# Expert stages unrolled, with tokens gathered ahead and the second matrices on chip

**Profiler page.** One profiled execution on the slowest core, in us unless ns is written; L12 is line 12 of the kernel. 1 busy time (PEld: TensorE's weight loads), 2 busy tenths in 40 slices (PEclk: granted clock), 3 DMA queues, 4 the chain that ended last, 5 costly groups with the idle time before them and its releaser, 6 DMA issues.

```text
span 969.4 us, 22377 instructions
## 1 busy us (share of the span) xinstructions
PE 748.9 (77%) x8869; PEld 503.0 (52%) x8869; DVE 546.5 (56%) x1244; ACT 408.3 (42%) x980; POOL 284.8 (29%) x305
## 2 busy tenths in 40 slices
PE   4829999999999999999999544670588984268850
PEld 3405666665566656666666343660454563268750
DVE  5706666667656676666666772113667568624322
ACT  3606555655555565555654313430223231033320
POOL 0013332322233233332331005526042420033215
PEclk9959999999999999999999856875689896579995
DMA  8430033010410104002000115771000000079843
GB/s 298 59 40 1 2 52 50 2 23 2 74 28 2 23 6 82 15 9 76 2 2 2 22 44 149 224 170 50 3 1 2 0 1 25 21 246 285 272 139 81
DMA packets 36613, 62.72 MB, mean 65 GB/s; under 512 B 8816, under 2 KB 24432, under 8 KB 36400
## 3 DMA queue, kind: packets, MB, share of 16 engines
q1 hardware_dynamic: 25632, 51.33, 19.6%
q0 software_dynamic: 2688, 5.51, 3.3%
q10 hardware_dynamic: 8208, 4.66, 1.6%
HBM read 52.83 MB, written 8.65 MB: 63 GB/s over the span
## 4 chain that ended last, share of the span: by engine, by line
PE 66%; DMA 13%; DVE 11%; POOL 4%; issue 3%; ACT 1%; SPq 1%; ACTq 0%; POOLq 0%; DVEq 0%
PE banks L1178 15%; PE banks L1237 14%; PE banks L1244 9%; DMA ring<-in_experts_dram 7%; PE banks L1279 6%; PE banks L1295 6%; DMA q<-query_halves 3%; POOL x_norm L492 3%; PE banks L1389 2%; PE banks L1465 2%; PE banks L1495 2%; PE banks L1211 2%; PE banks L1486 2%; PE banks L1400 1%; PE banks L1386 1%
## 5 line engine op out<-in xcount | busy, mean ns | idle before, releaser
L1041 ACT ACTIVATE probs<-banks,neg_max 128x512 f32<-128x512 f32 x256 | 176.1, 688 | 211.7 <-DVE neg_max L649 211.1
L649 DVE TENSOR_REDUCE neg_max<-banks 128x1 f32<-128x512 f32 x256 | 175.7, 686 | 116.0 <-PE banks L1244 115.7
L1237 PE MATMUL banks<-rel_k,q2st 128*128 128x512 f16 x512 | 156.3, 387 | 24.2 <-POOL q2st L447 22.4
L443 POOL TENSOR_TENSOR qst<-q,cst_h 128x512 f16<-128x512 f16 x64 | 66.5, 1039 | 302.7 <-PE banks L1244 297.4
L1178 PEld LDWEIGHTS banks<-cst,probs 128*128 128x128 f32 x1024 | 128.1, 141 | 49.6 <-issue 0.6
L1178 PE MATMUL banks<-cst,probs 128*128 128x128 f32 x1024 | 153.8, 273 | 0.0
L644 DVE COPY ring<-banks 128x512 f32<-128x512 f32 x128 | 88.4, 690 | 61.3 <-PE banks L1178 59.9
L1244 PE MATMUL banks<-k,qst 128*32 128x512 f16 x1024 | 102.8, 391 | 0.0
L1279 PE MATMUL banks<-ring,rel_v 128*16 128x128 f32 x2048 | 100.3, 273 | 0.3 <-DVE ring L644 0.3
L447 POOL TENSOR_TENSOR q2st<-q,cst_h 128x512 f16<-128x512 f16 x64 | 88.0, 1375 | 35.6 <-DMA q<-query_halves 35.6
L1048 ACT COPY ring<-banks 128x512 f32<-128x512 f32 x128 | 74.0, 578 | 2.6 <-PE banks L1178 1.5
(11 more groups left out here) (196 smaller groups left out, 1019.5 us busy)
## 6 DMA issues: line engine op xcount, KB each, us to landing
ring<-in_experts_dram SPq DMA_DIRECT2D x23, 836.0 KB, 5.9
ring<-in_experts_dram SPq DMA_DIRECT2D x29, 321.0 KB, 3.9
q<-query_halves SPq DMA_DIRECT2D x64, 128.0 KB
rel_v<-in_rel_v_dram SPq DMA_DIRECT2D x1, 3584.0 KB, 17.2
results_by_expert<-k ACTq DMA_DIRECT2D x52, 64.0 KB, 3.7
tokens<-x_norm SPq DMA_DIRECT2D x8, 256.0 KB, 2.2
q<-in_x_dram SPq DMA_DIRECT2D x4, 256.0 KB, 5.0
query_halves<-q SPq DMA_DIRECT2D x8, 128.0 KB, 2.1
```

Source lines behind the costliest of these rows:

```text
L443: pool.tensor_tensor(qst[:, u], bc(q4[:, lb % 2].rearrange("p b q l -> p (b q) l")[:, :, lanes].unsqueeze(3), shape), bc(m_h4.unsqueeze(1) ...
L649: dve.tensor_reduce(neg_max[:, n % 3:n % 3 + 1], scores_bank(n), AX.X, ALU.max, negate=True).then_inc(max_ready, 1)
L1041: act.activation(probs[:, n % 3, :], scores_bank(n), ACT.Exp, bias=neg_max[:, n % 3:n % 3 + 1], accum_out=row_sum[:, b, g:g + 1]).then_inc ...
L1237: pe.matmul(scores_bank(n), q2st[:, u, HQ * b:HQ * b + HQ].rearrange("p q l h -> p (q l h)"), rel_k[:, half, XW - L - QG * g:XW - QG * g], ...
```

**Timings so far.**

| | us |
|---|---|
| median of 3 runs (lowest, highest) | 978.35 (972.42, 1028.11) |
| profiled execution's own time / its span | 971.27 / 969.4 |
| first expert stage, first hidden product to the end of the last result product | 593.01 to 655.07 |
| last result product to the last of the 16 result gathers landed | to 680.3 |
| second expert stage, the same two points | 855.75 to 938.83 |
| last result gather landed / end of the span | 963.8 / 969.4 |

**Reference program.**

```python
# layer 0: E = 14 experts, hidden width F = 256
assignments = argmax(x @ router_w)            # and a weight per token from the softmax
hid = gelu(x @ w1[e] + b1[e])                 # 128 -> 256
y = (hid @ w2[e] + b2[e]) * weight            # 256 -> 128
# layer 1: E = 8 experts, hidden width F = 512
a, g = split(x @ w1[e] + b1[e])               # 128 -> 2 x 512
y = (a * sigmoid(g)) @ w2[e] + b2[e]          # 512 -> 128
x = x + gate * y
```

**Patch.** The loops of both expert stages are written out, so that tile numbers, slots and semaphore counts are constants. The second matrices and the output biases of all experts are loaded once per stage, before the tiles, and stay on chip; TensorE and VectorE read the tile's expert number into a register and address them by it. Only the first matrix and its bias are loaded per tile, into 10 slots (first stage) or 8 (second). Every tile has its own token buffer; GpSimd gathers with the column of the index table itself, up to 8 gathers in flight. Results have 8 buffers instead of 4, stored by ScalarE as before. In the first stage VectorE, not ScalarE, copies the transposed tile. In the second stage each of a tile's four gate operations waits for its own sigmoid instead of all four; as before, they stand ahead of the bias addition of the tile before.

```diff
 
 T0 = NT + E0 - 1
 T1 = NT + E1 - 1
-UT = 4
+XS = 8
+YS = 8
...
         r_one = in_k4(2304, 128).bitcast(F16).rearrange("p (c e) -> p c e", e=EP)
-        x_row = in_k4(2432, 512).rearrange("p (u d) -> p u d", u=UT)
-        y_row = in_k4(2944, 512).rearrange("p (u d) -> p u d", u=UT)
+        y_row = in_k4(2432, YS * D).rearrange("p (u d) -> p u d", u=YS)
...
-        widths = [(E, f1, F, f1 // P, f1 + F + f1 // P + D) for E, f1, F in ((E0, F0, F0), (E1, 2 * F1, F1))]
-        expert = [big[:, 0:UT * w[4]].rearrange("p (u w) -> p u w", u=UT) for w in widths]
+        nbias = (F0 // P, 2 * F1 // P)
+        widths = (F0 + nbias[0], 2 * F1 + nbias[1])
+        expert = [ring[:, 0:SLOTS[n] * widths[n]].rearrange("p (u w) -> p u w", u=SLOTS[n]) for n in range(2)]
...
+        def stays(buf, lo, E, w):
+            return buf[:, lo:lo + E * w].rearrange("p (e w) -> p e w", e=E)
+
+        w2_stay = (stays(ring, SLOTS[0] * widths[0], E0, F0), stays(later, 0, E1, F1))
+        b2_stay = (stays(ring, SLOTS[0] * widths[0] + E0 * F0, E0, D), stays(ring, SLOTS[1] * widths[1], E1, D))
+        x_row = [later[:, lo:lo + T * D].rearrange("p (j d) -> p j d", d=D) for lo, T in ((2048, T0), (4096, T1))]
...
+            e, f1 = expert[n], (F0, 2 * F1)[n]
+            return e[:, :, 0:f1], w2_stay[n], e[:, :, f1:f1 + nbias[n]], b2_stay[n]
...
+        def uses(ring, n, j):
+
+            u = j % ring[n]
+            return j // ring[n] + 1 + (len(range(u, T0, ring[0])) if n and u < ring[0] else 0)
...
-                def load(j, u, E=E, n=n):
-
-                    e = sp.value_load(t_e[0:1, cut(j)], min_val=0, max_val=E - 1)
-                    return expert[n][:, u, :], expert_rows[n][bass.ds(e, 1), :, :].rearrange("e p w -> p (e w)")
-
-                def refill(j, u, before=before, load=load):
-                    dst, src = load(j, u)
-                    sp.wait_ge(y_ready, before + j - UT + 1)
-                    sp.dma_start(dst, src).then_inc(s_tile[u], 16)
-
+                def load(j):
+
+                    e = sp.value_load(t_e[0:1, j:j + 1], min_val=0, max_val=E - 1)
+                    u = j % SLOTS[n]
+                    sp.dma_start(expert[n][:, u, :], expert_rows[n][bass.ds(e, 1), :, :].rearrange("e p w -> p (e w)")).then_inc(s_tile[u], 16)
+
+                if n:
+                    sp.wait_ge(at_turned, 1)
+                else:
+                    sp.wait_ge(rel_ready, NU)
+                    sp.wait_ge(val_ready, NU)
+                sp.dma_start(w2_stay[n].rearrange("p e w -> p (e w)"), t[f"w2_{n}"]).then_inc(s_w2, 16)
+                sp.dma_start(b2_stay[n].rearrange("p e w -> p (e w)"), t[f"b2_{n}"]).then_inc(s_b2, 16)
...
                 sp.wait_ge(r_tile, n + 1)
-                for u in range(UT):
-                    dst, src = load(u, u)
-                    sp.dma_start(dst, src).then_inc(s_tile[u], 16)
-                with sp.Fori(1, T // UT) as k:
-                    for u in range(UT):
-                        refill(k * UT + u, u)
-                for j in range(T // UT * UT, T):
-                    refill(j, j % UT)
+                for j in range(SLOTS[n]):
+                    load(j)
+                for j in range(SLOTS[n], T):
+                    sp.wait_ge(y_ready, before + j - SLOTS[n] + 1)
+                    load(j)
...
-                def index(j, u):
-
-                    known = isinstance(j, int)
-                    if not known or j >= 1:
-                        pool.wait_ge(s_idx, before + j)
-                    if not known or j >= UT:
-                        pool.wait_ge(x_turned, before + j - UT + 1)
-                    pool.tensor_copy(idx_cur[:, u:u + 1], tok_of[:, cut(j)]).then_inc(s_idx, 1)
-
-                def gather(u):
-                    pool.indirect_dma_start(out=x_row[:, u, :], out_offset=None, in_=x_rows,
-                                            in_offset=bass.IndirectOffsetOnAxis(ap=idx_cur[:, u:u + 1], axis=0)).then_inc(s_xrow[u], 16)
+                def gather(j):
+
+                    if j >= XS:
+                        pool.wait_ge(s_xrow[j % XS], 16 * uses((XS, XS), n, j - XS))
+                    pool.indirect_dma_start(out=x_row[n][:, j, :], out_offset=None, in_=x_rows,
+                                            in_offset=bass.IndirectOffsetOnAxis(ap=tok_of[:, j:j + 1], axis=0)).then_inc(s_xrow[j % XS], 16)
...
+                for j in range(T):
+                    gather(j)
+                for u in range(YS):
+                    pool.wait_ge(s_yrow[u], 16 * uses((YS, YS), n, T - 1 - (T - 1 - u) % YS))
...
-                def gate(j, u):
-
-                    dve.wait_ge(e_act, before + j + 1)
+                def ready(j):
+
+                    dve.wait_ge(x_turned, before + j + 1)
+                    dve.tensor_copy(xT[:, j % 2, :], W[4 + j % 2][:, 0:P]).then_inc(x_ready, 1)
+
+                def gate(j):
+
                     for f in range(F // P):
-                        ins = dve.scalar_tensor_tensor(hid[:, u % 2, f, :], W[2 * (u % 2)][:, P * f:P * f + P], b1[:, u, f:f + 1],
-                                                       hid[:, u % 2, f, :], ALU.add, ALU.mult)
+                        dve.wait_ge(e_act, T0 + F // P * j + f + 1)
+                        ins = dve.scalar_tensor_tensor(hid[:, j % 2, f, :], W[2 * (j % 2)][:, P * f:P * f + P],
+                                                       b1[:, j % SLOTS[n], f:f + 1], hid[:, j % 2, f, :], ALU.add, ALU.mult)
                     ins.then_inc(e_mul, 1)
 
-                def keep(j, u, stored):
+                def keep(j):
+
                     dve.wait_ge(e_done, before + j + 1)
-                    if stored is not None:
-                        dve.wait_ge(s_yrow[u], stored)
-                    dve.tensor_tensor(y_row[:, u, :], W[6 + u % 2][:, 0:P], b2[:, u, :], ALU.add).then_inc(y_ready, 1)
-
-                def tile(j, u, turn):
-                    if n and not (isinstance(j, int) and j == T - 1):
-                        gate(j + 1, (u + 1) % UT)
-                    keep(j, u, 16 * (turn + used(n, u)) if not isinstance(turn, int) or turn else None)
-
-                last = (T - 1) // UT
-                if n:
...
+                    if j >= YS:
+                        dve.wait_ge(s_yrow[j % YS], 16 * uses((YS, YS), n, j - YS))
+                    e = dve.value_load(t_e[0:1, j:j + 1], min_val=0, max_val=E - 1)
+                    dve.tensor_tensor(y_row[:, j % YS, :], W[6 + j % 2][:, 0:P], b2[:, cut(e), :].rearrange("p e d -> p (e d)"),
+                                      ALU.add).then_inc(y_ready, 1)
+
+                dve.wait_ge(r_tile, n + 1)
+                dve.wait_ge(s_b2, 16 * (n + 1))
+
+                if n == 0:
+                    ready(0)
+                for j in range(T + 1):
+                    if n == 0 and j + 1 < T:
+                        ready(j + 1)
+                    if n and j < T:
+                        gate(j)
+                    if j:
+                        keep(j - 1)
...
-                def ready(j, u):
+                def ready(j):
+
                     act.wait_ge(x_turned, before + j + 1)
-                    act.copy(xT[:, u % 2, :], W[4 + u % 2][:, 0:P]).then_inc(x_ready, 1)
-
-                def activate(j, u):
+                    act.copy(xT[:, j % 2, :], W[4 + j % 2][:, 0:P]).then_inc(x_ready, 1)
+
+                def activate(j):
+
                     act.wait_ge(e_hid, before + j + 1)
                     for f in range(F // P):
                         if n == 0:
-                            ins = act.activation(hid[:, u % 2, f, :], W[2 * (u % 2)][:, P * f:P * f + P], ACT.Gelu, bias=b1[:, u, f:f + 1])
+                            ins = act.activation(hid[:, j % 2, f, :], W[2 * (j % 2)][:, P * f:P * f + P], ACT.Gelu,
+                                                 bias=b1[:, j % SLOTS[n], f:f + 1])
                         else:
-                            ins = act.activation(hid[:, u % 2, f, :], W[2 * (u % 2) + 1][:, P * f:P * f + P], ACT.Sigmoid,
-                                                 bias=b1[:, u, F // P + f:F // P + f + 1])
-                    ins.then_inc(e_act, 1)
-
-                def store(j, u):
+                            act.activation(hid[:, j % 2, f, :], W[2 * (j % 2) + 1][:, P * f:P * f + P], ACT.Sigmoid,
+                                           bias=b1[:, j % SLOTS[n], F // P + f:F // P + f + 1]).then_inc(e_act, 1)
+                    if n == 0:
+                        ins.then_inc(e_act, 1)
+
+                def store(j):
+
                     act.wait_ge(y_ready, before + j + 1)
-                    act.dma_start(y_list[cut(j * P, P), :], y_row[:, u, :]).then_inc(s_yrow[u], 16)
...
+                    act.dma_start(y_list[j * P:j * P + P, :], y_row[:, j % YS, :]).then_inc(s_yrow[j % YS], 16)
+
+                if n:
+                    ready(0)
+                for j in range(T + 2):
+                    if n and j + 1 < T:
```

(87 more changed lines are left out.)

**Outcome.** Faster: a run takes 4.1% less time than it did.

| | us |
|---|---|
| after, median of 4 runs (lowest, highest) | 932.32 (928.6, 938.72) |
| before, the 4 runs beside them | 975.38 (967.29, 1028.11) |
| before, 19 and 7 runs beside the experiments | 971.51 and 973.69 |
| ratio after / before, 95% interval | 0.959 (0.950, 0.969) |
| profiled execution after: own time / span | 928.6 / 926.8 |

What follows compares the result with a forecast made beforehand. It took waiting, largely for weights, to bound the first stage and TensorE the second. Savings of 16 and 8 us, together 24 of 978.35, gave 954 us, set to 952 because the fastest earlier run took 972.42; range 936 to 970.

Steps and rivals of the forecast that it cites:

- The waits for weights go: Both expert stages: smaller loads and more slots remove TensorE's waits for expert weights, 14.9 us in the first, 11.2 in the second.
- The first stage, 1.6 us per tile, 16 us less: First expert stage: 29 tiles at 1.6 us instead of 2.14 us, 46 us in all, 16 us less.
- The second stage, 3.25 us per tile, 8 us less: Second expert stage: TensorE's 3.03 us plus a third of the register load, 3.25 us per tile, 75 us, 8 us less.
- The bound that the prediction gave it: Register load per tile on TensorE and VectorE: at most 0.6 us, from SyncE's 0.92 us per load with issue.
- The starts stay: Start of the stages: no gain, as first gathers share the queues with a burst of weight loads, 4.1 MB instead of 3.3.
- The sixteen result gathers at each end: End of each expert stage: these gathers, 1.24 us each, stay as they were.
- Nothing outside the stages: Rest of the kernel: nothing changed but where the tiles' data lie, so the gain must come from the two stages' tiles.
- The strongest counter-case: Both stages: register loads stop TensorE 0.6 us or more, code fetches, clock halves; lengths stay or grow 10 us, 985 us.

**Why the prediction was wrong.**

The kernel took 932.3 us; 952 us was predicted, with 936 to 970 us as the range. The direction was right and the gain too small: 26 us were forecast, some 40 us came (ratio 0.959).

**The main cause.** What bounded the first expert stage nearly from end to end, and the second for most of its length, was the turn of a weight slot. The addition of a tile's output bias frees the slot, the next load is issued and lands (in a median of 3.9 us for 321 KB), the hidden products of one tile and the result products of the one before run, and their addition frees the next slot. In the first stage this took 6.2 us, and four slots give three tiles per turn, so 2.1 us per tile; the stage's mean was 2.14 us. In the second stage one turn took 11.6 us, 3.9 us per tile, where the mean was 3.61 us. The change has 10 and 8 slots. The tiles of the two stages took, in us, each from one trace, and the whole kernel in the median (beside the two kernels with 945.6 and 944.7 us the kernel before took 973.7 us, beside the other experiments 971.5 us):

| slots, size of a load | first stage | second stage | kernel |
|---|---|---|---|
| four, whole experts (the kernel before) | 62.0 | 83.1 | 971.5 |
| four, whole experts, the rest of the change but nothing kept on chip | 66.8 | 77.9 | 968.5 |
| 10 and 5, whole experts, otherwise the same | 44.5 | 71.7 | 945.6 |
| four, first matrices alone | 61.7 | 73.3 | 961.2 |
| five, first matrices alone | 50.7 | 68.4 | 944.7 |
| 10 and 8, first matrices alone (the kernel after) | 43.4 | 67.7 | 932.3 |

So depth is worth 18 to 22 us in the first stage, which is all of its gain, and some 6 us in the second; in the medians of the whole kernel it is 23 to 29 us. Second matrices kept on chip, with the room for slots that they make, bring 1.1 and 4.0 us more, and 2.2 us at the two starts. The medians put 13 us on them (945.6 to 932.3 us), but the two traces had their first table of tiles 7.3 us apart, before any expert's products, so about half of the 13 us is not shown to be theirs. Writing out the loops alone gave nothing (972.6 against 971.5 us). What made the second stage 5.2 us shorter with whole experts in four slots (83.1 to 77.9 us) was not parted further, and it is little more than the 3.5 us by which writing out the loops alone moved a stage. The 4.8 us that the first stage lost there agree with a register load that the change puts behind SyncE's wait for the slot: 0.6 us more per turn, 0.2 us per tile, an estimate of 5 to 6 us for 29 tiles. No run put it back, so this stays an inference.

**The waits for weights go.** This held: 14.9 and 11.2 us of named waits went to none. The idle time that the page books before the weight loads of the same products, as "issue" (6.9 and 8.7 us) or as waiting for ScalarE's copy (7.6 and 5.4 us), is for the most part no further cost. It is the same pause in a second record: at 609.87 us the product waited 0.25 us for expert weights, and its weight load 0.46 us for "issue". TensorE's whole idle time in the stages fell from 17.6 to 4.3 us and from 13.7 to 0.8 us. The rest of the gain is busy time, 44.5 to 39.2 us in the first stage, where the granted clock rose from 0.81 to 0.91 as the waits went, and 69.4 to 66.9 us in the second, where it did not rise (0.98 and 0.96).

**The first stage, 1.6 us per tile, 16 us less.** It took 43.4 us, 1.50 us per tile, 18.6 us less: 1.29 us per tile from 596.7 to 614.8 us, close to the gathers' 1.25 us, and around 2 us or more for four of the last six, which waited for gathers that landed 5 to 9 us after their issue. In the 5 us from 615 us on the DMA engines were busy all the time (share 1.04) and moved only 129 GB/s, against 201 GB/s from 600 to 615 us; why stays open, as no run was made on it. A tile's nine products do not need the 1.26 us that the prediction had from busy time over count. In a stretch without gaps they start 0.11 us apart, and without register loads on TensorE and VectorE tiles followed at 1.00 to 1.07 us. With them five tiles took 1.29 us each at the end of the run with five slots, although all gathers had been issued some 10 us before. So in this stage the register loads are not hidden; on which of the two engines they show was not parted. Here it cost little, since the gathers came no faster and the last ones set the end: the run without these loads, 10 slots and whole experts, took 44.5 us.

**The second stage, 3.25 us per tile, 8 us less. This is the step that failed.** The prediction took 3.03 us, the distance of two tiles of before, for TensorE's own pace and added 0.22 us, a third of a register load. Both were wrong. That pair had a gap of some 0.2 us between the transposition and the first hidden product. The trace of before already held tiles without a gap, 2.79 us apart (862.74 to 865.53 us), and 25 products without a gap take 2.79 us after the change too, with a register load among them: here one per tile is hidden entirely. The bound that the prediction gave it, at most 0.6 us, held: three more per tile cost 74 us in all, 0.54 us each in the first stage, the effect of a clock that stayed at half included, and 0.26 us each in the second. The stage took 67.7 us, 15.4 us less: 7.3 us below the 75 us of the prediction, more than half of the gain that it missed in the stages.

**The starts stay.** They fell by 1.0 and 1.8 us, to 5.5 and 7.4 us from the table of tiles to the first hidden product; with whole experts in 10 and 5 slots they were 6.4 and 8.7 us, so the smaller loads shortened them. The sixteen result gathers at each end did stay at 22 us.

**Nothing outside the stages.** The change does nothing there, yet the two traces differ by 7.3 us outside them. 6.7 us arise in the first 65 us, where sixteen loads bring the queries back from DRAM. GpSimd's wait for them in the kernel before and in the kernel after:

```profile
POOL q2st L447 <- DMA q<-query_halves: 35.6, 1, 35.6
```

```profile
POOL q2st L450 <- DMA q<-query_halves: 29.5, 1, 29.5
```

GpSimd's first operation that needs them began at 65.2 us before and 58.5 us after, and between 59.7 and 64.6 us in the traces of the six experiments, whose code there is the same; this is the spread of single executions, not the change. Part of the distance to 952 us is the starting point: the prediction counted from 978 us, while many runs of before have their median at 971.5 us. The change itself is worth about 40 us. Tiles and starts show 36.8 us of it in the two traces; the few us that remain are within what single executions differ by.

**The strongest counter-case**, register loads that stop TensorE and a clock at half, did happen with four register loads per tile: the first stage ran at half clock throughout (0.50) and took 90.6 us. With one it did not: the clock, 0.85 in the mean up to 600 us, was granted in full from 600 to 615 us and stood at 0.83 from 620 to 630 us, when TensorE waited for gathers. Before the change it fell to 0.68 in the same stretch, as TensorE waited for weights.

**What to carry to other kernels.**

Before reckoning what a ring of buffers costs by its named waits, take one turn from the chain of waits (free, issue, land, use, free again), divide it by the tiles that a turn gives, and compare it with the stage's period; if they match, the ring is the bound, and smaller transfers help only by the little that they shorten the landing. Whatever stands between the wait and the issue, such as a register load, lengthens every turn. Idle time called "issue" or put down to a quick copy, in front of the very instruction that also waits for the ring, belongs to the ring, but it must not be added to the named wait: it can be the same pause in another record. The pace of an engine is the count of its instructions times their spacing in an unbroken stretch, not the busy time over the count and not the distance of two tiles that happen to be near each other.

**What the runs showed of the hardware.**

- In the first stage, loads of 129 KB landed in a median of 2.4 us with four slots, 2.7 us with five and 3.2 us with ten, loads of 321 KB in 3.6 to 3.9 us with four slots and 6.7 us with ten: with more in flight each one took longer, and the stage was still shorter. In the run with four register loads per tile, which spread the loads out, 129 KB took 2.3 us with ten slots.
- A register load from on-chip memory on TensorE's sequencer was hidden once per tile of 25 products; with four in a row each of the other three cost 0.26 us in the second stage and 0.54 us in the first, at half clock. Tiles of nine products were 1.00 to 1.07 us apart without register loads, where nothing was waited for, and 1.29 us with one on TensorE and one on VectorE.
- A register load between SyncE's wait and the issue of a load made it 1.05 us from the addition to the issue instead of 0.46 us.
- In the first stage with four register loads per tile TensorE was granted half its clock all along (0.50), 3.1 us per tile; with one it had the full clock for most of the stage (0.91 in the mean).
- An indirect gather of 128 rows kept GpSimd busy for 0.94 us, and the next began 0.30 us later, 1.25 us apart.
